# Second projections as three 16-bit products of split operands, with the weights split during the expert phase

**Profile.** How to read it: one execution, slowest core, us unless ns; L and a number is a source line. 1 busy time by engine, 2 the same in 40 slices (tenths; PEclk the granted TensorE clock), 3 DMA queues, 4 the chain that set the end, 5 groups by cost and what they waited for, 6 DMA issues and landing times. The chain is left out here.

```text
span 2079.6 us, 48702 instructions
## 1 busy us (share of the span) xinstructions
PE 1834.0 (88%) x18758; PEld 848.8 (41%) x18758; DVE 1616.4 (78%) x3006; ACT 1288.7 (62%) x2702; POOL 1149.1 (55%) x703
## 2 busy tenths in 40 slices
PE   6537756999999956969999999999999999999997
PEld 3337732233333344644442344444344444344334
DVE  7942376999999565436647999999999999999963
ACT  5412124688888800216774777777787778787785
POOL 8722462000000056331131988999999999989995
PEclk9768857799999956989997999999999999999998
DMA  1220017111111051146975232232232332332311
GB/s 47 36 47 3 0 60 263 37 47 46 40 47 47 12 162 53 50 123 254 343 295 169 69 83 76 69 83 73 73 83 67 78 83 63 83 79 66 83 27 42
DMA packets 194491, 180.20 MB, mean 87 GB/s; under 512 B 58740, under 2 KB 155124, under 8 KB 194052
## 3 DMA queue, kind: packets, MB, share of 16 engines
q1 hardware_dynamic: 185860, 170.01, 27.8%
q0 software_dynamic: 2944, 7.10, 1.1%
q10 hardware_dynamic: 5504, 0.73, 0.2%
HBM read 101.16 MB, written 75.26 MB: 85 GB/s over the span
## 5 line engine op out<-in xcount | busy, mean ns | idle before, releaser
L972 DVE TENSOR_REDUCE maxima_l<-max_l 128x1 f32<-128x512 f32 x1024 | 652.2, 678 | 46.3 <-PE max_l L1082 40.1
L948 POOL TENSOR_TENSOR part_sums_l<-probs_l 128x1024 f32<-128x1024 f32 x256 | 615.2, 2403 | 105.9 <-ACT probs_l L1038 93.0
L1038 ACT ACTIVATE probs_l<-exp_l 128x512 f32<-128x512 f32 x1024 | 568.0, 598 | 139.8 <-PE exp_l L1093 135.5
L1082 PE MATMUL max_l<-k_stack_l,q_stack_l 96*128 96x512 f16 x1024 | 399.5, 391 | 3.9 <-DVE pv_bank_l L964 2.9
L1093 PE MATMUL exp_l<-q_stack_l,k_stack_l 100*128 100x512 f16 x1024 | 390.1, 382 | 2.5 <-ACT probs_l L1038 1.6
L1300 DVE TENSOR_REDUCE maxima_l<-max_l 128x1 f32<-128x512 f32 x512 | 317.0, 682 | 16.9 <-PE max_l L1386 16.8
L1337 ACT ACTIVATE probs_l<-exp_l 128x512 f32<-128x512 f32 x512 | 279.3, 599 | 59.7 <-PE exp_l L1399 56.1
L1127 PE MATMUL pv_bank_l<-probs_l,v_ring_l 128*32 128x512 f32 x2048 | 273.6, 606 | 0.3 <-issue 0.3
L1082 PEld LDWEIGHTS max_l<-k_stack_l,q_stack_l 96*128 96x128 f16 x1024 | 100.1, 98 | 280.2 <-DVE maxima_l L972 188.7
L1810 POOL IOTA rows_e<- 128x32 int32 x1 | 0.2, 184 | 386.3 <-POOLq L26 386.3
L979 DVE TENSOR_TENSOR part_sums_l<-part_sums_l 128x512 f32<-128x512 f32 x128 | 182.6, 1426 | 13.8 <-POOL part_sums_l L948 13.7
(11 more groups left out here) (289 smaller groups left out, 2603.4 us busy)
## 6 DMA issues: line engine op xcount, KB each, us to landing
scratch_qk_l<-parts_g SPq DMA_DIRECT2D x128, 256.0 KB, 2.1
q_stack_l<-scratch_qk_l SPq DMA_DIRECT2D x192, 128.0 KB
k_stack_l<-scratch_qk_l SPq DMA_DIRECT2D x192, 128.0 KB
scratch_v_l<-v_g SPq DMA_DIRECT2D x16, 1024.0 KB, 4.2
v_ring_l<-scratch_v_l SPq DMA_DIRECT2D x64, 256.0 KB, 3.3
scratch_stack_l<-parts_c SPq DMA_DIRECT2D x16, 384.0 KB, 3.5
q_stack_l<-scratch_stack_l SPq DMA_DIRECT2D x64, 96.0 KB, 2.2
k_stack_l<-scratch_stack_l SPq DMA_DIRECT2D x64, 96.0 KB, 2.3
```

Of the source, the lines that this page charges most:

```text
L948: pool.tensor_tensor(part_sums[:, i, h, :, :], probs[:, i, h, 0:2, :], probs[:, i, h, 2:4, :], ALU.add).then_inc(pair_sum.sem, 1)
L972: dve.reduce_max(maxima[:, s % 2, at % NT, at // NT:at // NT + 1], max_bank(n, at)[:, :], AX).then_inc(max_taken.sem, 1)
L1038: act.activation(probs[:, i, at // NT, at % NT, :], exp_ps[at % 2][:, :], ACT.Exp, scale=a.scale).then_inc(prob_tile.sem, 1)
L1082: pe.matmul(max_bank(n, at)[:, :], qs[0:SHIFT_ROW, s % RING, h, k * P:(k + 1) * P], ks[0:SHIFT_ROW, s % RING, h, :], start=True, stop=True ...
```

**Starting point.**

| what | value |
|---|---|
| time, median of 3 runs | 2083.55 us (2082.32 to 2084.24) |
| span of the profiled execution | 2079.6 us |
| TensorE busy | 1834.0 us (88%) |
| VectorE busy | 1616.4 us (78%) |
| ScalarE busy | 1288.7 us (62%) |
| GpSimd busy | 1149.1 us (55%) |
| mean granted TensorE clock | 0.922 of full |
| experts, then second preparation, then attention of layer 1 | to about 920 us; projections 933.7 to about 1103 us; from then on |

**Task.**

```python
def _layernorm(x, axis=-1, eps=1e-05):
    m = jnp.mean(x, axis=axis, keepdims=True)
    v = jnp.var(x, axis=axis, keepdims=True)
    return (x - m) / jnp.sqrt(v + eps)

def _L1_attn_ref(x, w_qkv, w_out, b_out, ln_gamma, ln_beta):   # 32 heads of 32, w_qkv 128 x 3072
    scale = DIM_HEAD ** (-0.5)
    qkv = x @ w_qkv
    qkv = qkv.reshape(b, n, 3, HEADS, DIM_HEAD)
    qkv = jnp.transpose(qkv, (2, 0, 3, 1, 4))
    q, k, v = (qkv[0], qkv[1], qkv[2])
    dots = jnp.einsum('bhnd,bhmd->bhnm', q, k) * scale
    attn = jax.nn.softmax(dots, axis=-1)
    out = jnp.einsum('bhnm,bhmd->bhnd', attn, v)
    out = jnp.transpose(out, (0, 2, 1, 3)).reshape(b, n, HEADS * DIM_HEAD)
    out = out @ w_out + b_out
    ...

    # experts of layer 0, for 4096 tokens (E 8, F 512)
    idx = jnp.argmax(logits, axis=-1)
    mid = jax.nn.relu(jnp.einsum('th,ehf->etf', hn2, w1) + b1[:, None, :])
    y = jnp.einsum('etf,efh->eth', mid, w2) + b2[:, None, :]
    moe = y[idx, jnp.arange(hn2.shape[0])]

    # the whole
    x = x + _L0_attn_ref(_layernorm(x, axis=-1), ...)
    x = x + _L0_ffn_ref(_layernorm(x, axis=-1), ...)
    x = x + _L1_attn_ref(_layernorm(x, axis=-1), ...)
    x = x + _L1_ffn_ref(_layernorm(x, axis=-1), ...)
```

**Patch.** TensorE formed each projection tile as one product of 32-bit operands. Now the normalised, transposed x (scaled by 64) and the weights (scaled by 256) are each split into two 16-bit parts, and a tile is the sum in PSUM of three 16-bit products (`product`); whoever evacuates the tile multiplies by 1/(64 x 256). The weights are loaded at the start of the expert phase; there ScalarE scales them and makes the first parts, and VectorE makes the second parts in routes 4 to 9 of the expert loop. The first part of x is ScalarE's, the second VectorE's (`rest_of_x`). VectorE evacuates v tiles 1 and 4 of each batch, which were ScalarE's.

```diff
--- before.py
+++ after.py
@@ -1713,6 +1713,7 @@
 REGION = B * N + P
 ROW = D + 1
 DEPTH, SLOTS = 4, 8
+W_REST_AT = 4
 
 
 def moe(nc, g, ins, scratch):
@@ -1762,6 +1763,8 @@
         oneT_ps, oneT_sb, mid_ps, mid_sb = made("oneT_ps"), made("oneT_sb"), made("mid_ps"), made("mid_sb")
         midT_ps, midT_sb, y_ps, y_sb = made("midT_ps"), made("midT_sb"), made("y_ps"), made("y_sb")
         y_out = [sem(f"y_out{s}") for s in range(DEPTH)]
+        w_qkv, w_qkv_loaded, w_scaled, w_first = sb("w_qkv", [P, QKV]), sem("w_qkv_loaded"), sem("w_scaled"), made("w_first", W_PIECES)
+        w_piece = lambda i: slice(i * N, (i + 1) * N)
 
         def fill_tails(eng, experts):
             eng.wait_ge(tail_ready, 1)
@@ -1783,6 +1786,7 @@
                          ins["L0_ffn_b1"].rearrange("e f -> (e f)").partition_broadcast(P)).then_inc(experts_in, 16)
             sp.dma_start(b2[:, :, :].rearrange("p e d -> p (e d)"),
                          ins["L0_ffn_b2"].rearrange("e d -> (e d)").partition_broadcast(P)).then_inc(experts_in, 16)
+            sp.dma_start(w_qkv[:, :], ins["L1_attn_w_qkv"]).then_inc(w_qkv_loaded, 16)
 
             sp.wait_ge(zeros_ready, 2)
             spare = scratch.sorted[E_ * REGION:E_ * REGION + E_ * P, :].rearrange("(k p) c -> p k c", p=P)
@@ -1991,6 +1995,10 @@
                         dve.wait_ge(midT_ps.sem, midT_ps.made(i - 2, 0))
                     dve.tensor_tensor(mid[:, i % 2, :].unsqueeze(1), mid_bank[i % 2][:, :].unsqueeze(1), b1[:, bass.ds(expert[i], 1), :],
                                       ALU.add).then_inc(mid_sb.sem, 1)
+                if W_REST_AT <= i < W_REST_AT + W_PIECES:
+                    piece = i - W_REST_AT
+                    dve.wait_ge(w_first.sem, w_first.made(0, piece))
+                    did(dve.tensor_tensor(g.w_qkv[1][:, w_piece(piece)], w_qkv[:, w_piece(piece)], g.w_qkv[0][:, w_piece(piece)], ALU.subtract))
                 if i >= 3:
                     n = i - 3
                     dve.wait_ge(y_ps.sem, y_ps.made(n, 0))
@@ -1998,10 +2006,16 @@
                         dve.wait_ge(y_out[n % DEPTH], 16 * (n // DEPTH))
                     dve.tensor_tensor(y[:, n % DEPTH, :].unsqueeze(1), y_bank[n % 2][:, 0:D].unsqueeze(1), b2[:, bass.ds(expert.pop(n), 1), :],
                                       ALU.add).then_inc(y_sb.sem, 1)
+            settle()
 
         @block.scalar
         def _(act):
             act.wait_ge(zeros_ready, 2)
+            act.wait_ge(w_qkv_loaded, 16)
+            act.mul(w_qkv[:, :], w_qkv[:, :], W_SCALE).then_inc(w_scaled, 1)
+            act.wait_ge(w_scaled, 1)
+            for i in range(W_PIECES):
+                act.copy(g.w_qkv[0][:, w_piece(i)], w_qkv[:, w_piece(i)]).then_inc(w_first.sem, 1)
             fill_tails(act, range(E_ // 2, E_))
             for i in range(ROUTES):
                 act.wait_ge(midT_ps.sem, midT_ps.made(i, 0))
@@ -2103,8 +2117,14 @@
 
 QK_TILES = 2 * L1_ATT.heads * L1_ATT.width // P
 V_HALVES = L1_ATT.heads * L1_ATT.width // N
-
-
+QKV = 3 * L1_ATT.heads * L1_ATT.width
+W_PIECES = QKV // N
+
+ROW_SCALE, W_SCALE = 64.0, 256.0
+PRODUCT_SCALE = 1.0 / (ROW_SCALE * W_SCALE)
+
+
+V_BY_DVE = (1, 4)
 SUM_GROUPS = ((0, 1), (1, 2), (2, 4), (4, 6), (6, B))
 MOMENTS_AT = {0: 2, 1: 3, 3: 4}
 
@@ -2118,19 +2138,20 @@
         pb = lambda name: ctx.enter_context(nc.psum_tensor(name + "_ps_g", [P, N], F32))
         xnT_bank, bank = [pb(f"xnT{i}") for i in range(2)], [pb(f"ring{i}") for i in range(6)]
         R = len(bank)
-        w = sb("w", [P, 3 * a.heads * a.width])
         stats, mv, var_eps = sb("stats", [P, T, 6]), sb("mv", [P, T, 2]), sb("var_eps", [P, T])
         rstd, shift = sb("rstd", [P, T]), sb("shift", [P, T])
-        xn, xnT = sb("xn", [P, 2, NT, D]), sb("xnT", [P, 2, N])
+        xn, xnT = sb("xn", [P, 2, NT, D]), sb("xnT", [P, 2, 2, N], F16)
         parts = sb("parts", [P, QK_TILES, 2, N], F16)
         v = sb("v", [P, a.groups, NT, HG, a.width])
         v_cols = NT * V_HALVES
-        own, w_loaded, out_loaded = sem("own"), sem("w_loaded"), sem("out_loaded")
+        own, out_loaded = sem("own"), sem("out_loaded")
         made = lambda name, per=1: Product(sem(name), per)
         moments, rstd_ready, shift_ready, xn_ready = made("moments"), made("rstd_ready"), made("shift_ready"), made("xn_ready", NT)
-        xnT_ps, xnT_sb = made("xnT_ps"), made("xnT_sb")
+        xnT_ps, xnT_first, xnT_rest = made("xnT_ps"), made("xnT_first"), made("xnT_rest")
         made_ps = made("made_ps", QK_TILES + v_cols)
-        part0, part1, v_sb = made("part0", QK_TILES), made("part1", QK_TILES), made("v_sb", v_cols)
+        part0, part1 = made("part0", QK_TILES), made("part1", QK_TILES)
+        by_act = [i for i in range(v_cols) if i not in V_BY_DVE]
+        v_act, v_dve = made("v_act", len(by_act)), made("v_dve", len(V_BY_DVE))
         parts_stored, v_stored = g.ring.parts_stored, g.ring.v_stored
         group_of = lambda b: [n for n, (first, end) in enumerate(SUM_GROUPS) if first <= b < end][0]
         tiles_of = lambda n: slice(SUM_GROUPS[n][0] * NT, SUM_GROUPS[n][1] * NT)
@@ -2145,7 +2166,6 @@
 
         @block.sync
         def _(sp):
-            sp.dma_start(w[:, :], ins["L1_attn_w_qkv"]).then_inc(w_loaded, 16)
             sp.dma_start(g.w_out[:, :, :], ins["L1_attn_w_out"].rearrange("(c p) d -> p c d", p=P)).then_inc(out_loaded, 16)
             sp.dma_start(g.b_out[:, :], ins["L1_attn_b_out"].partition_broadcast(P)).then_inc(out_loaded, 16)
             for n, name in enumerate(("L1_ffn_w_freq_real", "L1_ffn_w_freq_imag")):
@@ -2162,7 +2182,8 @@
                     sp.dma_start(scratch.qk[s].rearrange("(b j g) h d r t -> b j (g h d) r t", b=B, g=per)[b, j],
                                  parts[:, i, :, :]).then_inc(parts_stored[i], 16)
                 for half in range(V_HALVES):
-                    sp.wait_ge(v_sb.sem, v_sb.made(b, (half + 1) * NT - 1))
+                    for ready, mine in ((v_act, by_act), (v_dve, V_BY_DVE)):
+                        sp.wait_ge(ready.sem, ready.made(b, len([i for i in mine if i < (half + 1) * NT]) - 1))
                     sp.dma_start(scratch.v.rearrange("(b g) p k h c -> b p g (k h c)", b=B)[b][:, groups_of(half), :],
                                  v[:, groups_of(half), :, :, :].rearrange("p g k h c -> p g (k h c)")).then_inc(v_stored, 16)
                 if b == 1:
@@ -2223,7 +2244,7 @@
                 for k in range(tiles.start, tiles.stop):
                     did(dve.bn_aggr(mv[:, k, :], stats[:, k, :]))
                 settle()
-                dve.tensor_scalar(var_eps[:, tiles], mv[:, tiles, 1], LN_EPS, None, ALU.add).then_inc(moments.sem, 1)
+                dve.tensor_scalar(var_eps[:, tiles], mv[:, tiles, 1], LN_EPS, ROW_SCALE ** -2.0, ALU.add, ALU.mult).then_inc(moments.sem, 1)
 
             def centre(n):
                 tiles = tiles_of(n)
@@ -2231,8 +2252,13 @@
                 dve.scalar_tensor_tensor(out=shift[:, tiles], in0=mv[:, tiles, 0], scalar=-1.0, in1=rstd[:, tiles],
                                          op0=ALU.mult, op1=ALU.mult).then_inc(shift_ready.sem, 1)
 
+            def rest_of_x(b):
+                dve.wait_ge(xnT_first.sem, xnT_first.made(b, 0))
+                dve.tensor_tensor(xnT[:, b % 2, 1, :], xnT_bank[b % 2][:, :], xnT[:, b % 2, 0, :], ALU.subtract).then_inc(xnT_rest.sem, 1)
+
             moments_of_x(0)
             centre(0)
+            rest_of_x(0)
             moments_of_x(1)
             centre(1)
             for b in range(B):
@@ -2248,7 +2274,17 @@
                         dve.wait_ge(filter_ps, 1)
                         dve.tensor_scalar(g.filter[:, :], filter_bank[:, 0:D], D ** 0.5 / D, None, ALU.mult).then_inc(filter_sb, 1)
                     dve.wait_ge(part0.sem, part0.made(b, i))
-                    dve.tensor_tensor(parts[:, i, 1, :], bank_of(b, i)[:, :], parts[:, i, 0, :], ALU.subtract).then_inc(part1.sem, 1)
+                    dve.scalar_tensor_tensor(out=parts[:, i, 1, :], in0=bank_of(b, i)[:, :], scalar=PRODUCT_SCALE, in1=parts[:, i, 0, :],
+                                             op0=ALU.mult, op1=ALU.subtract).then_inc(part1.sem, 1)
+                if b + 1 < B:
+                    rest_of_x(b + 1)
+                if b:
+                    dve.wait_ge(v_stored, 16 * V_HALVES * b)
+                for i in V_BY_DVE:
+                    half, k = i // NT, i % NT
+                    dve.wait_ge(made_ps.sem, made_ps.made(b, QK_TILES + i))
+                    dve.tensor_scalar(v[:, groups_of(half), k, :, :], bank_of(b, QK_TILES + i)[:, :].rearrange("p (g h d) -> p g h d", h=HG, d=a.width),
+                                      PRODUCT_SCALE, None, ALU.mult).then_inc(v_dve.sem, 1)
 
         @block.scalar
         def _(act):
@@ -2265,7 +2301,7 @@
                 act.wait_ge(xnT_ps.sem, xnT_ps.made(b, 0))
                 if b >= 2:
                     act.wait_ge(made_ps.sem, made_ps.made(b - 2, QK_TILES + v_cols - 1))
```

(30 more changed lines are left out.)

**Predicted.** The prediction took TensorE to bound the projections: 40 us saved at its pace, less 8 us for VectorE and DMA, is 32 us, so 2083.5 becomes 2051.5 us. It predicted 2052 us, range 2041 to 2065.

**After the run.** The edit saved 1.6% of the run time.

The changed kernel takes 2049.97 us (median, 2045.67 to 2051.57) beside 2082.95 us of the kernel before in the same rounds: a ratio of 0.9839 with a 95% interval of 0.9824 to 0.9854, 33.0 us less. The profiled execution of the changed kernel has a span of 2044.0 us, the quickest of its runs.

The account below looks back on a forecast made before the run.

Parts of the forecast that it names:

- TensorE's pace: In the projections, three 16-bit products a tile cut TensorE's batch from 21.0 to about 15.9 us, saving 40 us.
- VectorE's share of the loss: In projection batches 0, 1 and 3, moments take VectorE past 16 us a batch: 4 to 8 us come back.
- The stores: Projection stores near the queues' full rate, 6.3 MB in 16 us, hold tiles up; 8 us lost together with VectorE.
- ScalarE: In each projection batch, evacuations, the first half of x and normalising take ScalarE 15.1 us.
- The start and the weights: At the projections' start, 1.36 us saved against 0.7 lost, about even; splitting weights in the experts costs nothing or 2 us.
- The end: With one batch left over for DMA at the end, projections end near 1070 instead of 1103 us.
- The strongest way to the other side: Saturated stores delay the attention's first loads and the clock falls, giving back all 32 us, 2088 us; slower 0.02.

**Why the prediction was right, and where a term was not.**

Main cause: the change makes the projections shorter because TensorE, which bounded them, needs three 16-bit products for a tile in place of one 32-bit product, about 0.65 instead of 0.86 us. The stage shrank from 173.1 to 137.8 us, and the kernel from 2082.95 to 2049.97 us (ratio 0.9839, 0.9824 to 0.9854). With a fourth product added and all else of the change kept, the stage was back at 174.6 us and the time at 1.0013 (1.0003 to 1.0023) of the kernel before. The forecast was 2052 us, in a range of 2041 to 2065. Its main step, TensorE's pace, held; that the sum came within 2 us is in part luck, as two of its terms did not hold as they were argued.

- TensorE's pace. The prediction took 170 ns off a record's duration for its overlap with the next and put a 16-bit product at 212 ns and a batch at 15.9 us in place of 21.0. In the trace 24 products start within 5.18 us, 216 ns each, and a steady batch takes 16.0 us: right. By the Trainium skill, page "FP8 and Floating Point Precision", section "TensorE Precision Notes", a true 32-bit product is four passes through the array. The runs agree: with four 16-bit products to a tile the stage took 174.6 us, with the 32-bit ones 173.1.
- VectorE's share of the loss. The prediction added up record durations to more than 16 us of VectorE's work in the three batches in which it also takes moments (means and variances for the normalisation), and expected 4 to 8 us back there. Place and size were right: of the 41 us, 35.3 were kept, and 4.5 of the missing ones are new idle time of TensorE (6.0 us in the projections, before the change 1.4), all of it waiting for VectorE: 1.7 us in each of two of these batches, which take 18.0 us in place of 16.0, and 2.6 us where it was 1.1 in the first. With the moments of batches 2 to 7 left out TensorE's idle time fell to 0.9 us and the stage to 131.5 us. The reason was not the sum, though. In such a batch of 18.0 us VectorE was busy for 16.05 us, and with both v tiles taken off it for 14.9 us, and TensorE waited as long in both cases (11.3 us in 20 places). What fits this is that the moments come in one piece: for 3.7 us VectorE empties no bank, and TensorE fills six at 0.65 us a tile in an estimated 3.9 us, less the banks that are full already. Taking some 1.2 us of v tiles elsewhere off VectorE left the idle time as it was, and taking 2.3 us out of this piece, which leaves 1.5 us of it, ended the 1.7 us in both batches.
- About 1 us more of the 41 was not kept, and no run divides it. A part is the clock at the start: TensorE ran at half clock for 4.4 us after its first product, before the change for 2.9 us, 1.5 us longer at half speed, an estimated 0.7 us. The prediction had no term for it.
- The stores. The prediction let the nearly full queue hold up the end of the projections, together with VectorE. This term was wrong. The queue did fill, to 405 GB/s from 998 us on, but with a quarter of v stored, 296 GB/s, the stage took 137.4 us and the kernel 0.9837 of the one before: the same. The evacuations of v waited 3.9 us for their stores in the changed kernel, and none of this reached TensorE, whose waits were all for VectorE. The sum survived by luck, since 8 us had been put down for both together.
- ScalarE. The prediction added durations of records, 15.1 us a batch. Back to back its evacuations start 0.48 us apart, not 0.60, so it had more room; and with all v tiles given back to it, the kernel took 0.9833 (0.9816 to 0.9849) of the one before. VectorE's two v tiles bring nothing that these runs can measure. By the Trainium skill, page "ScalarE: Activation LUTs", section "What ACT_TABLE_LOAD costs", back-to-back ACTIVATEs overlap by about 93 ns. Six of 597 ns in 3.00 us overlap by about 120 ns each, so the trace agrees in kind and is somewhat above.
- The start and the weights. The prediction called the start about even and gave the split of the weights nothing or 2 us, since VectorE stood waiting for TensorE in the experts. The row of the kernel before that it rests on is this one, 57.6 us of waiting:

```profile
L1992 DVE TENSOR_TENSOR mid_e<-mid_ps_e,b_e 128x512 f32<-128x512 f32 x40 | 27.7, 692 | 57.6 <-PE mid_ps_e L2064 57.6
```

  The first product came 0.4 us later (934.1 after 933.7), which says little, as it came anywhere from 929.9 to 935.8 us in the traces of the kernels with the change. What bounds the cost is the run with TensorE's time per tile as before: everything else of the change together cost 0.13% (0.03 to 0.23%), some 3 us.
- The end. The prediction let the projections end near 1070 instead of 1103 us. The last one had in fact started at 1106.8 us before, and starts at 1071.9 now.
- The strongest way to the other side was that late stores would hold up the attention's loads and the clock would fall. The second group's loads were issued 8.5 us after the first maximum where it had been 1.5 us before, but the attention took 898.6 us from its first to its last maximum before, after, and with a quarter of v stored. It did not come about.

What stays open: the changed kernel's runs spread over 6 us (2045.67 to 2051.57). The experts, whose code is the same in all the changed kernels, ended their last addition between 912.6 and 918.6 us in the traces, and one dip of the clock can cost 2 us in the projections; how much of the spread each makes was not measured. So the profile's 35.6 us (2079.6 less 2044.0, one execution of each) and the timed 33.0 us are not in conflict. Also open is the division of the 3 us that the rest of the change costs between the experts and the projections.

**What to carry to other kernels.**

When the bounding engine is made faster, look at the next ones in each sub-stage, not on average, and at their longest piece of other work beside the time that the buffers between them cover. VectorE had 25% to spare over most batches, and yet 3.7 us of moments in one piece, against six banks, left TensorE idle for 1.7 us in each of two batches. Taking two v tiles off VectorE changed nothing, while leaving out 2.3 us of moments in each of three batches shortened the stage by 6.3 us. Past that point a faster first engine is worth little: a third fewer products gave 4.2 us of stage where 41 stood on paper. And a queue at its full rate is a limit only if some buffer runs out: here it cost nothing at three products, while with two products ScalarE's v tiles waited 15.4 us for their stores.

**What the runs showed of the hardware.**

Record durations overstate back-to-back work on all three engines: 379 ns for a 16-bit product that comes every 0.22 us, 597 ns for an evacuation of ScalarE that comes every 0.48 us, and on VectorE eight of 686 ns in 5.22 us, one every 0.65 us.

The 16 DMA engines held 405 GB/s for some 80 us of stores, at a busy share of 1.05; before the change a steady batch moved 300 GB/s at a share of 0.78. And the same wait of 2.1 us of TensorE, in the same place, was followed once by the clock at half (0.50 from 946 to 948 us, with all v tiles by ScalarE) and twice by the full clock (1.00, in the changed kernel and with a quarter of v stored), so a short wait can cost more than its length, and does not do so every time.
